# Products of few columns split into four of 32 rows, two constants made by GpSimd, late transfers placed behind scores, and a new static order of the work

### What is the reference?

```python
# block 0: attention and mixture of experts
h = ln(x) + silu(t) @ W_ada.T + b_ada
q, k, v = split(h @ Wqkv.T)                  # 16 heads of 64
q, k = ln_head(q), ln_head(k)
x = x + softmax(q k^T / 8) v @ Wout.T
gate = softmax(x @ Wgate.T); vals, idx = top_k(gate.T, tokens / 8)
x[idx] += (gelu(ln(x[idx]) @ fc1.T + b1) @ fc2.T + b2) * vals
# blocks 1 and 2: shift and scale from silu(t), two feed-forward pairs each
x = x + gate_msa * (gelu(mod(ln(x)) @ w1 + b1) @ w2 + b2)     # block 1 has two of these, masked
x = x + gate_mlp * (gelu(mod(ln(x)) @ ff1) @ ff2 + b)
# block 3: graph attention in two directions within a sequence, 16 heads of 8, first 20 nodes as keys
self = concat(x, q_or_0) @ W_self.T + b_self
x = x + relu(self + sum_d attention_d(self, adj))
```

### What was edited?

1. A product with few columns in its moving operand (4, 8 or 16) is issued as four products, each with 32 of the 128 columns of the stationary operand and so with 32 rows of the output: `shift_scale` (4 columns; two products at the start, six late), `fold_gate` (8) and `fold_values` (16), eight products each.
2. The identity (64 KB of `early`) and the centring matrix (64 KB of `x_first`) are no longer loaded: GpSimd makes them with memset and affine_select in tiles of their own. The first centring waits for GpSimd's count and its own weights, no longer for `x_first`.
3. TensorE's products of zeros at the start are five instead of four and wait for the first memset alone.
4. The transfers `adj` and `wout` wait for the second scores, `rows` for the third, and those of `fc1` and `fc2` for the fourth to sixth instead of the second to fifth.
5. GpSimd takes the norm of groups 1 and 2 ahead of clearing tiles of the graph attention; `attnT_own` is cleared there too.
6. The lists of calls of ScalarE, VectorE and TensorE are written anew: the same calls, but for the counts of two waits, in another order.

```diff
-EARLY = [("cond", B), ("w_ada", P), ("ident", P), ("cols", NCOL), ("wgate", E), ("tie", G)]
+EARLY = [("cond", B), ("w_ada", P), ("cols", NCOL), ("wgate", E), ("tie", G)]
...
+            sp.wait_ge(s_done, 2)
             sp.dma_start(adj[:, :], T["adj"]).then_inc(d_adj, 16)
             sp.dma_start(wout[:, :, :], T["wout"]).then_inc(d_wout, 16)
+            sp.wait_ge(s_done, 3)
             sp.dma_start(rows_sb[:, :], T["rows"].partition_broadcast(P)).then_inc(d_rows, 16)
-
             for j, dst in enumerate((fc1, fc2)):
                 for h in range(4):
-                    sp.wait_ge(s_done, 2 + (4 * j + h) // 2)
+                    sp.wait_ge(s_done, 4 + (4 * j + h) // 3)
...
@@ gpsimd
+            nc.gpsimd.memset(wg_blk[:, :, :, :], 0.0).then_inc(const_done, 1)
+            nc.gpsimd.memset(centring[:, :], 0.0).then_inc(const_done, 1)
+            nc.gpsimd.memset(ident, 0.0).then_inc(const_done, 1)
+            pool.wait_ge(const_done, 3)
+            first, second = centring[:, 0:HD], centring[:, HD:P]
+            nc.gpsimd.affine_select(first, first, [[0, HD]], ALU.is_ge, -1.0 / HD, base=-HD, channel_multiplier=1).then_inc(const_done, 1)
+            nc.gpsimd.affine_select(second, second, [[0, HD]], ALU.is_gt, -1.0 / HD, base=HD, channel_multiplier=-1).then_inc(const_done, 1)
+            pool.wait_ge(const_done, 5)
+            for a, diagonal in ((centring[:, :], 1.0 - 1.0 / HD), (ident, 1.0)):
+                nc.gpsimd.affine_select(a, a, [[-1, P]], ALU.not_equal, diagonal, base=0, channel_multiplier=1).then_inc(const_done, 1)
             nc.gpsimd.memset(neghalf[:, :], -0.5).then_inc(const_done, 1)
             nc.gpsimd.memset(eps0[:, :], EPS0).then_inc(const_done, 1)
-            nc.gpsimd.memset(wg_blk[:, :, :, :], 0.0).then_inc(const_done, 1)
             nc.gpsimd.memset(eps12[:, :], EPS12).then_inc(const_done, 1)
-            pool.wait_ge(const_done, 4)
+            pool.wait_ge(const_done, 10)
             nc.gpsimd.memset(kT[:, :, :, :, :], 0.0).then_inc(own_zero, 1)
-            nc.gpsimd.memset(attnT_own[:, :, :], 0.0).then_inc(own_zero, 1)
...
+            token_rstd(1)
             clear_graph()
-            token_rstd(1)
             token_rstd(2)
...
@@ tensor, shift_scale
-                    last = M(ADA[:, GB * (2 * k + j):GB * (2 * k + j + 1)], mid(f"{name}{k}"), siluT[:, 0:GB], start=True, stop=True)
+                    for q in range(4):
+                        qs = slice(32 * q, 32 * (q + 1))
+                        last = M(ADA[qs, GB * (2 * k + j):GB * (2 * k + j + 1)], mid(f"{name}{k}")[:, qs], siluT[:, 0:GB], start=True, stop=True)
...
@@ tensor, fold_gate
-                    last = M(own_bank(1, 1)[:, E * r:E * (r + 1)], wout_nat[:, P * r:P * (r + 1)], wgate, start=True, stop=True)
+                    for q in range(4):
+                        last = M(own_bank(1, 1)[32 * q:32 * (q + 1), E * r:E * (r + 1)], wout_nat[:, P * r + 32 * q:P * r + 32 * (q + 1)], wgate,
+                                 start=True, stop=True)
...
@@ tensor, fold_values
-                    last = M(wu[:, r % 4, :, r // 4, :], wv_nat[:, r, :], wg_blk[:, r, :, :], start=True, stop=True)
+                    for q in range(4):
+                        qs = slice(32 * q, 32 * (q + 1))
+                        last = M(wu[qs, r % 4, :, r // 4, :], wv_nat[:, r, qs], wg_blk[:, r, :, :], start=True, stop=True)
...
@@ tensor, the start of the list
-            pe.wait_ge(const_done, 4)
-            for _ in range(4):
+            pe.wait_ge(const_done, 1)
+            for _ in range(5):
                 M(S1[:, 0:2 * P].rearrange("p (r t) -> p r t", t=P), zeros, zeros.unsqueeze(1).to_broadcast([P, 2, P]), start=True, stop=True)
-            pe.wait_ge(d_x0, 16)
+            pe.wait_ge(const_done, 7)
             centre(0)
...
             queries_keys(0, 1)
-            transpose_h(1)
             centre(2)
             centre(3)
             queries_keys(0, 2)
+            transpose_h(1)
             queries_keys(0, 3)
+            heads_T(0, 0)
             queries_keys(1, 0)
-            heads_T(0, 0)
+            queries_keys(1, 1)
+            heads_T(0, 1)
+            heads_T(0, 2)
+            queries_keys(1, 2)
+            heads_T(0, 3)
             shifts_and_scales()
             transpose_h(2)
-            heads_T(0, 1)
-            heads_T(0, 2)
-            queries_keys(1, 1)
-            heads_T(0, 3)
-            queries_keys(1, 2)
             queries_keys(1, 3)
             fold_gate(0)
-            scores(0)
             fold_gate(1)
-            queries_keys(2, 0)
             fold_gate(2)
             fold_gate(3)
+            queries_keys(2, 0)
+            scores(0)
...
```

More of the change, by code:

```diff
@@ L101, in need @@
                 eng.wait_ge(s, n)
-        x_all = sb("x_all", [P, 1 + G, D])
-        centring, x = x_all[:, 0, :], x_all[:, 1:1 + G, :]
+        x = sb("x", [P, G, D])
+        centring = sb("centring", [P, P])
+        ident = sb("ident", [P, P])[:, :]
         early = sb("early", [P, NEARLY])
@@ L126, in at_early @@
             return early[:, o:o + w]
-        condT, w_adaT, ident, wgate, tie_step = (at_early(n) for n in ("cond", "w_ada", "ident", "wgate", "tie"))
+        condT, w_adaT, wgate, tie_step = (at_early(n) for n in ("cond", "w_ada", "wgate", "tie"))
         def col(name):
@@ L630, in _ @@
             head_log(0, 2)
+            affine(0, 0)
             head_power(0, 2)
             square(1, 0)
-            affine(0, 0)
             head_log(0, 3)
+            square(1, 1)
             head_power(0, 3)
             affine(0, 1)
+            head_log(1, 0)
             affine(0, 2)
[L638 to L641, removed]
             square(1, 2)
             head_log(1, 1)
+            head_power(1, 0)
             head_power(1, 1)
+            affine(0, 3)
             square(1, 3)
+            head_log(1, 2)
+            copy_gate_blocks(0)
+            copy_gate_blocks(1)
+            head_power(1, 2)
             square(2, 0)
-            exponent(0)
[L648 to L653, removed]
-            square(2, 1)
[L655 to L659, removed]
+            head_log(1, 3)
+            affine(1, 0)
+            affine(1, 1)
+            head_log(2, 0)
+            head_power(1, 3)
+            head_power(2, 0)
+            exponent(0)
+            square(2, 1)
             copy_folds()
-            head_power(2, 1)
             affine(1, 2)
@@ L665, in _ @@
             square(2, 3)
+            head_log(2, 1)
+            head_power(2, 1)
             head_log(2, 2)
             copy_aT(0)
+            copy_values(0)
             head_power(2, 2)
+            head_log(2, 3)
             square(3, 0)
+            head_power(2, 3)
             exponent(1)
-            head_log(2, 3)
-            copy_values(0)
-            head_power(2, 3)
+            copy_values(1)
+            affine(2, 0)
             head_log(3, 0)
-            copy_values(1)
+            square(3, 1)
+            affine(2, 1)
+            affine(2, 2)
             head_power(3, 0)
-            square(3, 1)
-            affine(2, 0)
-            affine(2, 1)
             head_log(3, 1)
+            square(3, 2)
+            square(3, 3)
             head_power(3, 1)
-            square(3, 2)
-            affine(2, 2)
             affine(2, 3)
-            square(3, 3)
+            copy_aT(1)
             square(4, 0)
-            copy_aT(1)
+            copy_gates()
             head_log(3, 2)
@@ L690, in _ @@
             head_power(3, 2)
+            affine(3, 0)
             head_log(4, 0)
             head_power(3, 3)
+            affine(3, 1)
+            head_power(4, 0)
             square(4, 1)
-            head_power(4, 0)
-            copy_gates()
-            affine(3, 0)
             exponent(2)
-            affine(3, 1)
-            head_log(4, 1)
             square(4, 2)
-            head_power(4, 1)
             affine(3, 2)
             affine(3, 3)
+            head_log(4, 1)
+            head_power(4, 1)
             square(4, 3)
+            square(5, 0)
+            copy_aT(2)
             head_log(4, 2)
-            square(5, 0)
+            head_log(4, 3)
+            copy_shares(0)
+            head_log(5, 0)
             head_power(4, 2)
             square(5, 1)
-            head_log(4, 3)
-            copy_shares(0)
-            copy_aT(2)
             head_power(4, 3)
-            head_log(5, 0)
-            head_log(5, 1)
             head_power(5, 0)
             affine(4, 0)
+            exponent(3)
+            square(5, 2)
+            head_log(5, 1)
             affine(4, 1)
-            exponent(3)
+            affine(4, 2)
+            head_power(5, 1)
             gate_exp(0)
-            square(5, 2)
-            affine(4, 2)
+            square(5, 3)
             affine(4, 3)
-            head_power(5, 1)
-            square(5, 3)
-            head_log(5, 2)
             copy_aT(3)
             square(6, 0)
+            head_log(5, 2)
```

(171 more changed lines are left out.)

137 lines of the change are left out of this document (55 added, 82 removed).

### What did one profiled run look like?

One profiled execution on the slowest core, in us unless ns is written; L12 is line 12 of the kernel. 1 busy time (PEld: TensorE's weight loads), 2 busy tenths in 40 slices (PEclk: granted clock), 3 DMA queues, 4 the chain that ended last, 5 costly groups with the idle time before them and its releaser, 6 DMA issues.

```text
span 140.5 us, 4935 instructions; the slowest of 8 cores (138.5 to 140.5 us)
## 1 busy us (share of the span) xinstructions
PE 132.5 (94%) x1958; PEld 97.5 (69%) x1958; DVE 110.8 (79%) x260; ACT 109.4 (78%) x250; POOL 33.6 (24%) x58
## 2 busy tenths in 40 slices
PE   6799999999999999999999998999999999899981
PEld 5497567866566746677487786899999565668751
DVE  0448999898989998999989989987997455423684
ACT  3227697897999899989989979998994787866270
POOL 8820030110240044084593321100001513000000
PEclk9999999999999999999999999999999999999998
DMA  4999996860800710807100000000000000000000
GB/s 109 212 304 306 363 326 201 304 241 0 297 6 0 237 67 5 297 6 245 63 7 0 5 5 0 5 5 0 5 2 2 5 0 0 0 0 0 5 0 23
DMA packets 4063, 12.84 MB, mean 91 GB/s; under 512 B 708, under 2 KB 1352, under 8 KB 3784
## 3 DMA queue, kind: packets, MB, share of 16 engines
q1 hardware_dynamic: 3896, 12.39, 27.0%
q10 hardware_dynamic: 144, 0.13, 0.4%
HBM read 12.45 MB, written 0.07 MB: 89 GB/s over the span
## 4 chain that ended last, share of the span: by engine, by line
PE 78%; ACT 9%; issue 4%; DVE 4%; DMA 3%; SPq 0%; ACTq 0%; DVEq 0%
PE PS_ALL L1364 17%; PE PS_ALL L1386 8%; PE PS_ALL L1396 6%; PE PS_ALL L1612 5%; PE PS_ALL L1596 5%; PE PS_ALL L1357 4%; PE PS_ALL L1370 4%; DMA fc<-in_wqk 3%; PE PS_ALL L1420 3%; ACT kT L554 3%; PE PS_ALL L1409 2%; ACT sq L526 2%; PE PS_ALL L1848 2%; PE PS_ALL L1437 2%; PE PS_ALL L1838 1%
## 5 line engine op out<-in xcount | busy, mean ns | idle before, releaser
L1364 PE MATMUL PS_ALL<-wqk,hT 128*128 128x512 f32 x64 | 32.6, 611 | 0.0
L526 ACT ACTIVATE sq<-PS_ALL 128x512 f32<-128x512 f32 x32 | 18.8, 594 | 6.2 <-PE PS_ALL L1364 5.6
L882 DVE TENSOR_REDUCE ss<-sq 128x8 f32<-128x512 f32 x32 | 21.2, 677 | 1.8 <-ACT sq L526 1.4
L890 DVE TENSOR_TENSOR qkn<-PS_ALL,rstd 128x512 f32<-128x512 f32 x32 | 21.5, 680 | 0.1
L1386 PEld LDWEIGHTS PS_ALL<-early,qkn 128*128 128x128 f32 x128 | 14.6, 142 | 6.6 <-issue 4.4
L1386 PE MATMUL PS_ALL<-early,qkn 128*128 128x128 f32 x128 | 18.3, 276 | 0.7 <-DVE qkn L890 0.5
L554 ACT ACTIVATE kT<-PS_ALL,early 64x512 f32<-64x512 f32 x24 | 17.9, 769 | 0.1
L363 POOL TENSOR_TENSOR smx<-smx,rden 128x512 f32<-128x512 f32 x6 | 7.1, 1190 | 33.6 <-DVE rden L928 33.6
L1364 PEld LDWEIGHTS PS_ALL<-wqk,hT 128*128 128x128 f32 x64 | 10.2, 192 | 5.3 <-issue 2.9
L546 ACT ACTIVATE qT<-PS_ALL,early 128x512 f32<-128x512 f32 x16 | 12.1, 774 | 1.0 <-PE PS_ALL L1386 1.0
L1357 PE MATMUL PS_ALL<-fc,early 128*128 128x256 f32 (+3 forms) x34 | 10.9, 422 | 0.0
(11 more groups left out here) (226 smaller groups left out, 261.9 us busy)
## 6 DMA issues: line engine op xcount, KB each, us to landing
fc<-in_fc SPq DMA_DIRECT2D x8, 512.0 KB, 4.7
mid_sb<-in_mid SPq DMA_DIRECT2D x1, 1666.0 KB, 17.2
rows_sb<-in_rows SPq DMA_DIRECT2D x1, 1286.0 KB, 21.2
fc<-in_wqk SPq DMA_DIRECT2D x4, 256.0 KB, 6.0
mid_sb<-in_ada SPq DMA_DIRECT2D x1, 512.0 KB, 8.3
wout_nat<-in_wout_nat SPq DMA_DIRECT2D x1, 512.0 KB, 9.2
wv_nat<-in_wv_nat SPq DMA_DIRECT2D x1, 512.0 KB, 10.3
wv<-in_wv SPq DMA_DIRECT2D x1, 512.0 KB, 11.6
```

The costliest lines, as they stand in the source:

```text
L526: AC(sq[:, c % 2, :], qk_bank(c), ACT.Square).then_inc(sq_done, 1)
L882: V.tensor_reduce(ss[:, 8 * c:8 * (c + 1)], sq[:, c % 2, :].rearrange("p (h d) -> p h d", d=HD), AX.X, ALU.add).then_inc(ss_done, 1)
L890: V.tensor_tensor(heads(qkn[:, cs]), heads(qk_bank(c)), over(rstd[:, 8 * c:8 * (c + 1)], 8, HD), ALU.mult).then_inc(qkn_done, 1)
L1364: M(qk_bank(c), hT[:, P * g:P * (g + 1)], wqk[:, CH * c:CH * (c + 1)], start=True, stop=True).then_inc(qk_mm, 1)
```

### How fast was the old version?

| what | value |
|---|---|
| time, median of 3 runs | 142.63 us (142.25 to 143.11) |
| the profiled execution's own time | 142.25 us |
| its span, slowest core / all cores | 140.5 us / 138.5 to 140.5 us |
| TensorE matmuls busy | 132.5 us (94%) |
| VectorE / ScalarE / GpSimd busy | 110.8 / 109.4 / 33.6 us |
| chain of waits, shares of the span | TensorE 78%, ScalarE 9%, issue 4%, VectorE 4%, DMA 3% |
| `early`, one transfer | 183.0 KB, 3.8 us to landing |
| `x_first`, one transfer | 128.0 KB, 3.9 us to landing |
| `wqk0` to `wqk3`, four transfers | 256.0 KB each, 6.0 us to landing |
| data moved in 0 to 5 us / 5 to 10 us | 147 / 259 GB/s |
| VectorE / ScalarE busy in 30 to 50 us | 18.71 / 18.15 of 20 us |

### What was expected?

From 22 to 107 us TensorE was taken as the bound, VectorE and ScalarE close behind. Gains of 1.5 + 0.4 + 0.4 + 0.4 + 0.2 = 2.9 us gave 139.7 us, range 137.6 to 141.8 in 8 cases of 10.

### Did it help?

Change in run time: +1.9%.

The changed kernel took 145.62 us (median of 4 runs, 144.36 to 146.54), the kernel before 142.44 us beside it: ratio 1.019, 95% interval 1.0105 to 1.0274. It is slower by about 1.9%, where 139.7 us had been forecast. Disturbed executions, in which one die is slower at a lower clock or the time lies over 1.5% above the kernel's fastest, are left out of all ratios here, and where too few were left for a ratio, the undisturbed times are given.

A forecast was written before the change was run, and what follows sets the result against it.

The forecast's parts named there:

- the term of 1.5 us for the split products: Early shift_scale, fold_gate and fold_values: 18 products each give back about 0.13 us, 2.3 in all, 1.5 us counted, VectorE being 94% busy.
- GpSimd's new constants: At the start: the constants GpSimd makes, done before 5 us, hold nobody up; no cost counted.
- The late transfers: Weight transfers issued later land before they are used and cost nothing.
- The six late products: Late shift_scale products on the chain: 1.24 us falls to 0.8 when split, a gain of 0.4 us.
- the new order: Reordered calls of the engines: taken as worth a gain of 0.2 us.
- less data ahead of wqk0: At the start: with 128 KB less ahead, at 147 to 259 GB/s, wqk0 lands some 0.4 us earlier.
- an earlier full rate: First centring: five products of zeros end near 5.6 us, removing TensorE's pause and slow running after it; 0.4 us counted.
- The rival named: Head normalization: TensorE waits 0.4 us in each of eight groups, GpSimd's selects 1 us late; 143.9 us; slower given 0.08.

### Why was the prediction wrong?

**Main cause.** The changed kernel was forecast at 139.7 us and took 145.62, against 142.44 before, because TensorE ran out of instructions. The prediction took 0.13 us off for each of 18 early products that are cut in four, 2.3 us in all, and counted 1.5 of it. The time of the products did fall: with the stops nearly gone, the sixteen that fold the gate weights (all of the 18 but two) took 1.9 us of TensorE instead of 4.0 (core 1). But each of them now is four times as many TensorE instructions, and they stand right beside the scores, which are short instructions too. TensorE ran the 256 recorded instructions up to the 443rd in 3.7 us, where the kernel before took 8.6. It so used up the instructions that it had before the next block of 16 KB came. It stood still for 2.2 to 3.5 us on six cores, always behind the 443rd recorded instruction, and was then granted half its clock for a while: 0.50 from 26 to 32 us on the slowest core, whose mean clock was 0.976. A second such pause, of 1.2 us at 78.6 us, stands on that core too. Splitting these sixteen alone, in the kernel before, made it slower by 4.0% (147.60 us, interval of the ratio 1.0342 to 1.0466) with that stop on all eight cores; with the sixteen whole again in the changed kernel, the stop behind the 443rd instruction was gone everywhere. The step that failed is the term of 1.5 us for the split products: durations of instructions were summed without asking whether the instructions are there in time.

**Why the block came late.** Holding 1666 KB of weights back until the first scores were done let the packet of instructions start at 19.5 to 22.0 us on six cores instead of 22.9 to 23.9, left stops of at most 1.1 us, and brought the time from 145.62 to 143.43 us, with all products split and the order unchanged. Before the change, TensorE passed the same count at 28.6 us or later, at least 3.7 us after the packet had started, so nothing was seen. The late data are only a part of it. Once no data were in its way, the packet started 1.8 to 2.4 us after TensorE's 188th recorded instruction (256 before the one that it stops at) on 14 of the 16 cores of the two kernels with these weights held back (in one of them the memsets are later too), and the instruction behind the 443rd never ran sooner than 2.2 us after the packet had started. From the 188th instruction to the one behind the 443rd it so took 4.2 us or more on those cores, and TensorE had run the 256 in 3.7: a stop of 0.4 to 1.1 us was left even there. The Trainium skill (Runtime: NRT & Kernel Launch, section Instruction fetch mechanics) says that instructions are refilled in blocks of 16 KiB, 256 instructions, and that crossing a boundary is mostly hidden. Here the block size agrees with the 16 KB packets and with stops at counts 443 and 2491, which are 8 x 256 apart; "mostly hidden" does not hold here, with stops of up to 5.1 us.

**A cost that was not in the sum.** The prediction had the earlier norm of groups 1 and 2 on GpSimd, and the memsets that it pushes back, nowhere in its sum, and priced GpSimd's new constants at nothing. The constants did cost nothing: all four selects ended by 2.6 us. But the memsets, moved behind that norm, now run beside VectorE's normalizations, which took 1.84 or 3.59 us instead of 0.34. This part alone, in the kernel before, gave 144.52 and 145.09 us beside 142.06. In the changed kernel it is mostly hidden, since TensorE would have waited for its instructions anyway: the two cores that VectorE held longest had the shortest spans, 140.4 and 140.8 us. With the memsets moved behind the next norm and nothing else, the stop grew to 2.8 to 4.3 us and the time stayed at 146.51 us. The late transfers, priced at nothing as well, may have a cost too: pauses like the 1.2 us at 78.6 us on the slowest core appear only in the kernels that hold the weights of the experts back, but this was not tried. Only with the memsets and the 1666 KB of weights both moved later did the kernel reach 140.90 us, 1.3% faster than before.

**What of the sum was right.** The six late products fell from 1.24 to 0.58 us, and from the end of the experts to the end the span of core 1 shrank from 33.5 to 33.1 us: 0.4 us, as forecast. With memsets and weights both later, the two cores of that kernel on which no stop of TensorE was over 0.75 us needed 129.7 and 129.5 us from the first product of queries to the end, where the eight cores of the kernel before needed 130.4 to 131.1 us, the middle 130.6. That is 1.0 us by the middle; less the 0.4, some 0.6 us is left for the early products and the order together, where 1.7 was counted.

Two cores can tell these terms apart. On both VectorE was held for 1.84 us, TensorE was idle for 0.57 us because of it, and "issue" took no more than 0.2 us anywhere behind that: with the early products whole and the rest of the change in place, core 1 needed 131.6 us for the same stretch; with them split and the 1666 KB later, core 3 needed 129.6. So splitting the early products gave about 2.0 us where no stop followed, more than the 1.5 counted. The 131.6 us are 1.0 more than the middle before; 0.6 of it is the wait for VectorE, and the late products had taken 0.4 off, so by this estimate the rest of the change, the new order before all, costs 0.8 us where a gain of 0.2 was counted. It rests on one core of each kernel, and the order alone was not tried.

**The start.** The forecast was 0.4 us for less data ahead of wqk0 and 0.4 us for an earlier full rate. (128 KB at the 259 to 147 GB/s that it names are 0.5 to 0.9 us, so its own figures give more than 0.4.) On core 1 the first product of queries came at 8.0 us instead of 7.8: nothing. But before, the cores differed, from 7.6 to 10.0 us, and the latest, core 3, had the longest span (140.5 us); now the latest was at 8.3 us. For the metric, which is the slowest core, the start was worth up to 1.7 us, twice the forecast. The trace shows it as the clock: before, the full clock is recorded only from 9.3 and 10.0 us on for cores 6 and 3, whose first eight instructions of centring took 2.0 us, and from 5.4 us or sooner for the others (1.1 to 1.3 us); now it is from 6.9 us or sooner for all. Which of the start's changes did it was not tried.

**The way to the other side.** The rival named was a new order that makes TensorE wait for VectorE's and ScalarE's norm of the heads in each of eight groups, with GpSimd's constants late by 1 us, at 143.9 us. The time came out on that side, but by another way: from the fourth group on, core 1 took 105.8 us to the end with the changed kernel and 106.0 us with the one before, the 0.4 us of the late products included, so the order costs 0.2 us there at most. What it may cost lies ahead of that: with the early products whole, core 1 needed 25.8 us from the first product of queries to the fourth group, 0.57 of it the wait for VectorE, where six of the eight cores before needed 24.4 to 24.6.

### What carries over to other kernels?

Before cutting matmuls into many short ones, count the instructions, and look in the trace where the engine's blocks of instructions arrive: a burst of short instructions can save nothing if the engine reaches the end of a block before the next has come, and large transfers under way make it come later. Here 256 instructions in 3.7 us were too many even without those transfers, and 256 in 8.6 us were not too many with them. When work on GpSimd is moved, look at what VectorE does in the new place; memsets that were free ahead of VectorE's normalizations held one of them for 1.8 to 3.6 us. And when a part is undone and nothing changes, look at the cores one by one: here two losses hid each other, and each experiment on the changed kernel with one of them away, or in part, still measured 143.4 to 146.5 us.

### What did the runs show of the hardware that was not expected?

- TensorE's instruction behind the 443rd ran never sooner than about 2.2 us after the start of the 16 KB packet, in every kernel with a stop: packet and instruction at 23.7 and 26.0 us with the memsets later, 26.4 and 29.0 us with the early products split alone in the kernel before, 20.7 and 23.0 us with memsets and weights later (core 0 each). In the profile it is only "issue" idle time; the count of instructions gives it away.
- The wait on the memsets is not for one of them: in one form VectorE's instruction ended with the second memset (1.84 us), in the other with the third (3.59 us), and which form a core got changed from core to core and from kernel to kernel (cores 0 and 6 of the changed kernel, cores 0, 2 and 5 with the early products whole). The Trainium skill (SBUF — State Buffer, section Who interferes with whom) says that VectorE in a 2-port mode, which tensor_scalar can enter, and GpSimd share a port pair, and that whoever issues first keeps it for the whole instruction while the other fully blocks. The trace agrees that VectorE's normalization, which on core 0 starts 0.08 us behind the first memset, did not end until a memset had, but it was held over two or three memsets of 0.95, 0.95 and 1.8 us on end, not for one. Whether it ran in a 2-port mode is not shown.
- Behind the idle time of 2.3 us that the long form makes, core 6 of the changed kernel was granted half the clock from 14.6 to 18.0 us; core 0, with the same idle time, was not (mean 0.998). Stretches of core 6, as above:

```profile
14.00:16.00 2.00, 2.00 (x4) 0.85 (x5) 1.67 (x5) 0.82 (x3) 0.00 (x0) 0.65 1.00 279
16.00:18.00 2.00, 2.00 (x7) 1.25 (x6) 1.43 (x6) 0.77 (x2) 0.00 (x0) 0.50 1.11 368
```
- Smaller stops at 71 to 82 us, up to 1.7 us, appear behind the 2491st instruction (the 2235th and others with the early products whole) on some cores in all five kernels that hold the weights of the experts back to the fourth scores and later, and not in the kernel before and the two made from it, which issue them from the second on. That these late transfers cause them was not tried.
